# Graph attention over an 8192 x 8192 adjacency matrix: a new in-order schedule, stores behind the loads, and a rewritten ending

**Trace summary.** The page is one execution under the profiler, slowest core; times in us unless marked ns, Lnnn a source line. Parts: engine busy times, 40 slices in busy tenths (PEclk is TensorE's granted clock), DMA queues, the critical chain, the costliest instruction groups (busy, mean ns, idle before and its releaser), DMA issues. The chain is left out here.

```text
span 743.6 us, 11791 instructions
## 1 busy us (share of the span) xinstructions
PE 576.2 (77%) x3025; PEld 361.7 (49%) x3059; DVE 535.6 (72%) x2033; ACT 517.9 (70%) x418; POOL 435.1 (59%) x678
## 2 busy tenths in 40 slices
PE   0848897786887978787788788877778779867884
PEld 0414564553555555454445555554444455544573
DVE  1446788676778786878878877777777787866653
ACT  0756587676788786778788877777778887748211
POOL 2014566566677575757766665666666765646652
PEclk9987899799988897999988999999999998896655
DMA  8999999999999999999999999999999999995010
GB/s 356 322 427 430 423 421 423 428 419 417 422 399 420 414 429 426 424 428 427 426 426 428 426 427 428 427 425 429 426 427 427 429 424 426 426 375 236 22 30 15
DMA packets 34823, 285.57 MB, mean 384 GB/s; under 512 B 5881, under 2 KB 14225, under 8 KB 18417
## 3 DMA queue, kind: packets, MB, share of 16 engines
q1 hardware_dynamic: 20544, 272.64, 87.2%
q0 software_dynamic: 5120, 8.42, 3.2%
q10 hardware_dynamic: 9136, 4.26, 2.0%
HBM read 283.18 MB, written 4.19 MB: 386 GB/s over the span
## 5 line engine op out<-in xcount | busy, mean ns | idle before, releaser
L514 ACT ACTIVATE adj_squared<-adj_sb 128x4096 bf16<-128x4096 int32 x128 | 461.7, 3609 | 17.4 <-DMA adj_sb<-in_adj 16.8
L638 PE MATMUL fold<-adj_sb,bit_ident 128*128 128x512 bf16 x1023 | 300.7, 443 | 7.6 <-DMA adj_sb<-in_adj 4.6
L455 POOL DMA_INDIRECT nb<-in_x,index x160 | 165.7, 1036 | 100.9 <-issue 66.2
L638 PEld LDWEIGHTS fold<-adj_sb,bit_ident 128*128 128x128 bf16 x1024 | 109.2, 107 | 148.9 <-issue 57.6
L347 POOL TENSOR_SCALAR edge_row<-row_iota,edge_in 128x128 f32<-128x128 int32 x186 | 113.8, 623 | 0.3 <-DVE edge_in L913 0.3
L636 PE MATMUL fold<-col_no,ident_bf 128*128 128x512 bf16 x96 | 38.9, 405 | 92.6 <-DMA adj_sb<-in_adj 92.5
L435 POOL TENSOR_SCALAR empty_diag<-ident,counts 128x128 f32<-128x128 f32 x64 | 47.4, 745 | 106.1 <-PE x_att_ps L689 74.0
L852 DVE MAX8 top_map<-fold 128x8 f32<-128x512 f32 x128 | 87.8, 696 | 29.9 <-PE fold L638 28.2
L534 ACT ACTIVATE y_out<-y,shift,rstd 128x128 f32<-128x128 f32 x64 | 28.1, 486 | 96.4 <-POOL shift L426 96.4
L636 PEld LDWEIGHTS fold<-col_no,ident_bf 128*128 128x128 bf16 x128 | 15.9, 124 | 122.6 <-issue 100.2
L686 PE MATMUL x_att_ps<-spread,nb 128*128 128x128 f32 x384 | 68.1, 323 | 0.6 <-POOL spread L414 0.6
(11 more groups left out here) (107 smaller groups left out, 699.8 us busy)
## 6 DMA issues: line engine op xcount, KB each, us to landing
adj_sb<-in_adj SPq DMA_DIRECT2D x128, 2048.0 KB, 11.3
out<-y_out ACTq DMA_DIRECT2D x32, 128.0 KB, 13.6
nb<-in_x,index POOLq DMA_INDIRECT x160, 6.2
W_sb<-in_L_gnn_W ACTq DMA_DIRECT2D x1, 64.0 KB, 7.7
x_sb<-in_x SPq DMA_DIRECT2D x4, 0.5 KB, 17.6
a_sb<-in_L_gnn_a ACTq DMA_DIRECT2D x2, 0.5 KB, 15.1
```

The lines of the kernel that those rows point to most:

```text
L455: nc.gpsimd.indirect_dma_start(out=nb_of(j, g)[:, c, :], out_offset=None, in_=x[:, :], in_offset=bass.IndirectOffsetOnAxis(ap=index[:, g, ...
L514: nc.scalar.activation(adj_squared[:, h % 2, :], adj_sb[:, h % LOAD_SLOTS, :], ACT.Square, accum_out=half_sum[:, h:h + 1]).then_inc(square ...
L638: last = nc.tensor.matmul(fold[:, h % LOAD_SLOTS, :], bit_ident[:, b, :], adj_low[:, h % LOAD_SLOTS, b * FOLD:(b + 1) * FOLD, 0], start=Fa ...
```

**Old kernel.**

| | us |
|---|---|
| time, median of 3 runs | 744.22 (743.67 to 744.83) |
| the profiled execution's own time | 745.41 |
| span in its profile | 743.6 |
| PE busy (share of the span) | 576.2 (77%) |
| DVE busy | 535.6 (72%) |
| ACT busy | 517.9 (70%) |
| POOL busy | 435.1 (59%) |
| HBM read | 283.18 MB |
| HBM written | 4.19 MB |

**Reference program.**

```python
def _L0_gnn_ref(input, adj, W, a):
    h = input @ W                                  # x is 8192 x 128, W 128 x 128
    a1 = a[:D_OUT, 0]
    a2 = a[D_OUT:, 0]
    e = (h @ a1)[:, None] + (h @ a2)[None, :]
    e = jnp.where(e > 0, e, ALPHA * e)             # ALPHA = 0.2
    e = jnp.where(adj > 0, e, NEG)                 # adj is 8192 x 8192 int32, ones with p = 0.000244
    attention = jax.nn.softmax(e, axis=1)
    h_prime = attention @ h
    return jax.nn.elu(h_prime)

x = _layernorm(x + _L0_gnn_ref(x, adj, L0_gnn_W, L0_gnn_a), axis=-1)
```

**Modification.** The pieces of a step are put into another order on TensorE, VectorE and ScalarE, and on ScalarE `scale` is done for the pair five steps back rather than four. On VectorE `lists` comes right behind the last pick. The last two pairs run through the ordinary step on SyncE, TensorE, ScalarE and VectorE (on GpSimd `back1` does), and what then remains is written out anew. The result is kept in place in `x_sb`; ScalarE stores nothing, and SyncE stores 12, 12, 3 and then single pairs after its last load. In the ending the last two pairs multiply by W into the banks of `fold` and the last sum has a bank of its own, VectorE spreads their weights (`spread_weights(nc.vector, ...)`) and scales them, with one GpSimd operation (`late_factors`) between, and the count of bad rows is taken earlier. Definitions, waits and a fallback for bad rows that follow from this are left out below.

```diff
 @block.sync
...
-                for g in range(GROUPS):
-                    sp.wait_ge(out_stored[g], 16 * BODIES)
+                for lo, hi in STORES:      # (0, 12), (12, 24), (24, 27), (27, 28), (28, 29), (29, 30)
+                    sp.wait_ge(scaled, hi)
+                    nc.sync.dma_start(out_tiles[:, lo * PAIR:hi * PAIR, :], x_sb[:, lo * PAIR:hi * PAIR, :]
+                                      ).then_inc(out_stored, 16)
+                for k, (j, g) in enumerate((back1, final)):
+                    sp.wait_ge(late_scaled, k + 1)
+                    nc.sync.dma_start(out_tiles[:, tiles_of(j, g), :], x_sb[:, tiles_of(j, g), :]
+                                      ).then_inc(out_stored, 16)
+                sp.wait_ge(out_stored, 16 * (len(STORES) + 2))
...
 @block.gpsimd
...
+                def late_factors(j, g):
+                    hold(pool, late_ready, g + 1, pool_spare)
+                    nc.gpsimd.tensor_tensor(rstd[:, g, :], late_var[:, g, :], minus_half[:], ALU.pow
+                                            ).then_inc(late_norm, 1)
...
                 steps(pool, step)
-                norm_factors(*back5)
-                mark_empty(*back2)
-                tally(*back2)
-                gather(*back2)
-                spread_weights(*back3)
-                edges_to_rows(nc.gpsimd, *back2)
-                tally(*back1)
-                edges_to_rows(nc.gpsimd, *back1)
+                step(*back1)
                 norm_factors(*back4)
                 mark_empty(*back1)
+                tally(*back1)
                 gather(*back1)
-                spread_weights(*back2)
+                edges_to_rows(nc.gpsimd, *back1)
+                spread_weights(nc.gpsimd, *back2)
                 tally(*final)
+                gather(*final)
+                mark_empty(*final)
                 norm_factors(*back3)
-                gather(*final)
-                spread_weights(*back1)
                 norm_factors(*back2)
-                mark_empty(*final)
-                spread_weights(*final)
-                norm_factors(*back1)
-                norm_factors(*final)
+                late_factors(*back1)
+                late_factors(*final)
...
 @block.scalar
                 def step(i, g):
-                    now, p1, p2, p3, p4 = (stage(i, g, k) for k in range(5))
+                    now, p2, p3, p5 = (stage(i, g, k) for k in (0, 2, 3, 5))
+                    if p5:
+                        scale(*p5)
                     square_half(*now, 0)
                     square_half(*now, 1)
-                    if p4:
-                        scale(*p4)
-                        store(*p4)
+                    square_half(*now, 2)
                     if p3:
                         copy_sums(*p3)
-                    square_half(*now, 2)
                     if p2:
                         exp_weights(*p2)
                     square_half(*now, 3)
...
+                step(*back1)
+                step(*final)
                 scale(*back4)
...
+                exp_weights(*back1)
                 copy_sums(*back2)
                 exp_elu(*back2)
...
                 copy_sums(*back1)
                 exp_elu(*back1)
+                scale(*back3)
+                exp_weights(*final)
+                scale(*back2)
                 copy_sums(*final)
                 exp_elu(*final)
...
 @block.tensor
                 def step(i, g):
                     now, p1, p2, p3 = (stage(i, g, k) for k in range(4))
                     fold_half(*now, 0)
-                    fold_half(*now, 1)
-                    fold_half(*now, 2)
                     if p1:
                         count_starts(*p1)
+                    fold_half(*now, 1)
                     if p3:
                         sum_neighbours(*p3)
                     if p1:
                         fill_edges(*p1)
                     if p2:
                         send_scores(*p2)
+                    fold_half(*now, 2)
+                    fold_half(*now, 3)
                     if p3:
                         times_W(*p3)
-                    fold_half(*now, 3)
                     if p2:
                         send_shares(*p2)
...
                 steps(pe, step)
-                fold_half(*back1, 0)
...
+                step(*back1)
+                step(*final)
                 count_starts(*final)
-                keep_warm(6)
+                keep_warm(8)
                 fill_edges(*final)
+                send_scores(*back1)
                 sum_neighbours(*back2)
-                send_scores(*back1)
+                send_shares(*back1)
                 times_W(*back2)
-                send_shares(*back1)
-                keep_warm(4)
+                sum_neighbours(*back1)
+                times_W(*back1)
+                keep_warm(8)
                 send_scores(*final)
-                sum_neighbours(*back1)
+                keep_warm(8)
                 send_shares(*final)
-                times_W(*back1)
-                keep_warm(2)
-                sum_neighbours(*final)
-                times_W(*final)
                 pe.wait_ge(bad_counted, 1)
                 nc.tensor.matmul(misc[0:1, 0:1], n_bad_f[:], ones[:, 0:1], start=True, stop=True
                                  ).then_inc(bad_summed, 1)
+                keep_warm(4)
+                sum_neighbours(*final)
+                times_W(*final)
...
 @block.vector
                 def step(i, g):
...
                     if p4:
                         finish(*p4)
-                    pick(*now, 0)
                     if p1:
                         route(*p1)
                     if p2:
                         neighbour_scores(*p2)
+                    pick(*now, 0)
                     if p1:
                         indices(*p1)
+                    pick(*now, 1)
                     if p2:
                         scores(*p2)
-                    pick(*now, 1)
-                    if p2:
                         weights(*p2)
                     pick(*now, 2)
                     pick(*now, 3)
+                    lists(*now)
                     if p2:
                         edge_weights(*p2)
-                    lists(*now)
...
+                step(*back1)
+                step(*final)
                 fresh_steps()
-                pick(*back1, 0)
...
                 route(*final)
+                neighbour_scores(*back1)
+                indices(*final)
+                scores(*back1)
+                weights(*back1)
                 finish(*back3)
...
+                edge_weights(*back1)
+                spread_weights(nc.vector, *back1)
                 dve.wait_ge(spread_ready, count(*back2))
                 edges_to_rows(nc.vector, *final)
...
                 neighbour_scores(*final)
+                count_bad()
                 scores(*final)
                 weights(*final)
                 edge_weights(*final)
+                spread_weights(nc.vector, *final)
+                finish(*back2)
                 finish(*back1)
+                keep_count()
+                scale_late(*back1)
                 finish(*final)
+                scale_late(*final)
```

More of the change, by code:

```diff
@@ L256, in graph_attention @@
         gathered = [sem(f"gathered{g}") for g in range(GROUPS)]
[L257 removed]
+        out_stored = sem("out_stored")
+        x_again = sem("x_again")
         iotas_ready = sem("iotas_ready")
@@ L281, in graph_attention @@
         norm_ready = sem("norm_ready")
+        late_ready = sem("late_ready")
+        late_norm = sem("late_norm")
+        late_scaled = sem("late_scaled")
         scaled = sem("scaled")
@@ L331, in steps @@
                     step(i, g)
+        STORES = [(0, 12), (12, 24), (24, GROUPS * BODIES - 5)] + [(GROUPS * BODIES - k, GROUPS * BODIES - k + 1)
+                                                                   for k in (5, 4, 3)]
+        x_back = adj_sb[:, 2:4, :].bitcast(fp32).rearrange("p s (t c) -> p (s t) c", c=D)
         final = (BODIES - 1, GROUPS - 1)
@@ L335, in graph_attention @@
         is_final = lambda j, g: isinstance(j, int) and (j, g) == final
+        is_late = lambda j, g: isinstance(j, int) and (j, g) in (back1, final)
+        in_pair = lambda bank: bank.rearrange("p (t c) -> p t c", c=256)
+        h_of = lambda j, g: in_pair(fold[:, g, :]) if is_late(j, g) else h_ps
+        x_att_of = lambda j, g: in_pair(fold[:, 2, :]) if is_final(j, g) else x_att_ps
+        tiles_of = lambda j, g: bass.ds(j * BODY + g * PAIR, PAIR)
         nb_of = lambda j, g: nb[:, GROUPS if is_final(j, g) else g, :, :]
@@ L349, in edges_to_rows, with spread_weights @@
             last_one.then_inc(edge_row_made, 1)
+        def spread_weights(eng, j, g):
+            spare = pool_spare if eng is nc.gpsimd else dve_spare
+            hold(eng, edge_w_ready, count(j, g), spare)
+            if not (first(j) and g == 0):
+                hold(eng, summed, count(j, g) - 1, spare)
+            for t in range(PAIR):
```

(115 more changed lines are left out.)

91 lines of the change are left out of this document (9 added, 82 removed).

**Estimate beforehand.** The prediction took the load stream as the bound until the last landing, then a serial chain. Its terms summed as 744.2 - 10 (stores) - 5 (stalls) - 12 (lists and folds) = 717 us, range 707 to 728.

**After the run.** Change in run time: -2.8%.

| | before | after |
|---|---|---|
| time, median (lowest to highest), us | 744.44 (743.67 to 744.83) | 723.52 (722.39 to 725.23) |
| ratio, 95% interval | | 0.9716 (0.9689 to 0.9744) |
| span in the profile, us | 743.6 | 722.3 |
| VectorE busy, us | 535.6 | 484.7 |

The change makes the kernel faster by 2.8%, 20.9 us. It lies 6.5 us above the predicted 717 us and inside the range of 707 to 728. A run more than 1.5% above the fastest of its kernel counts as slow; in what follows this holds for three of the ten runs of the kernel with the lists moved, whose median is over all ten, while every ratio is from fast runs alone.

What follows compares the result with a forecast made beforehand.

Steps and rivals of the forecast that it cites:

- That the load stream sets the time until the last landing, and the ending after it: Whole kernel: loads at about 427 GB/s bind until the last landing; then a serial chain, 48.6 us from last fold to end.
- Stores out of the stream, 10 us: Loading: about 28 of 32 stores fall under the loads, 13 us by packet time, 8.6 by bytes; taken as 10 us.
- Stalls of the old ending, 5 us: Slices 36 and 37 lack 52 and 191 GB/s; steady order for the last two steps saves about 5 us of stalls.
- the two terms on the landing: End of loading: 10 us from stores leaving the load stream and 5 us from stalls in the last two steps.
- The old landing, put at 679.6 us: Kernel before, slice 37: 236 of 427 GB/s in an 18.6 us slice puts the last landing near 669 + 10.3 = 679.6 us.
- the rate near 427 GB/s nearly throughout: Kernel before, loading: about 427 GB/s nearly throughout, falling only in slice 36 (375) and slice 37 (236).
- Folds and lists behind the last landing, 12 us: After the last landing: in steady order fold 3 follows by about 3 us, against 15.4 before, saving 12 us.
- The ending stays about as it was: After the last fold, 48.6 us: savings of 3 to 4 us, which spare products may cancel; deferred stores end under the chain.
- The spare products ahead of the last score products: Ending: keep_warm(8) ahead of send_scores and send_shares may cost as much as the 3 to 4 us saved there.
- The way to a slower time, a step that holds a slot too long: Steady step: load slot held 1 us beyond the 20.6 us step; over 29 steps 746 us; chance of slower 0.04.

**Why the direction and the ending were right, and the last landing came 6 us later than forecast.**

**What made the gain.** The kernel is faster by 20.9 us because its load stream now runs full at 427 GB/s without the stores, and because the last half is folded 2.4 us after it has landed, not 12.1 us. In the trace the first is worth 12.2 us (last landing at 670.7, before at 682.9) and the second 9.7. The largest single condition is the place of the lists: with them moved behind edge_weights and nothing else changed, the kernel took 742.8 us, a ratio of 0.9946 in place of 0.9716, 17 us of the gain. TensorE then stood 45 us in 200 before its count of starts, with the change 3 us, and the rate fell to 404 and 423 GB/s. Stores put back among the loads cost 7.5 us by the ratios (731.5 us), TensorE's old order 3.7 us (729.0 us), with overlapping intervals, but with a last fold that ended 3.3 us later. These parts overlap and don't add. ScalarE's new order and VectorE's other moves were not tried alone.

**That the load stream sets the time until the last landing, and the ending after it**: right. The three variants of the changed kernel whose last half landed 6 us or more later took 731.5 to 742.8 us.

**Stores out of the stream, 10 us**: right in mechanism. With 27 of the 32 stores put back alone, the last half was waited for 8.9 us longer, and by bytes at 427 GB/s it is 8.3 us. What the prediction left out is the condition: with the stores behind the loads but all three engines in the old order, the kernel took 740.9 us, and the stream ran at 411 to 421 GB/s between 360 and 600 us. The kernel before moved 427 there with its stores; they are 131 KB in a step of about 20.6 us, an estimate of 6 GB/s, so all else ran at about 421, and the old order gave it no more when the stores were gone. The room that the stores leave has to be used by engines that keep up.

**Stalls of the old ending, 5 us**: the step that failed, by size. The hole is there, 4.7 us of missing bytes between 666 and 674 us; ScalarE made it, which stood 9.94 us ahead of a square for an older pair's norm factors. But with the hole closed and the stores left among the loads (the kernel before, its last two pairs through its own ordinary step) the last half landed at 679.2 us instead of 682.9, 3.7 us earlier; and of the 12.2 us by which the change moved the landing, the stores account for 8.9, which leaves 3.3 for the hole and all else. A stream without a hole ends in a tail: with the stores back among the loads the full rate ended near 675.5 us while the last half landed only at 679.6. Behind the hole, the last half took just 8.8 us from issue to landing. So the two terms on the landing were forecast at 15 us and measured 12.2.

**The old landing, put at 679.6 us**: misread by 3.3 us. The prediction took it from the mean rate of the slice that begins at 669 us, as if the stream ran full from there until it stopped. But the hole reaches to 674 us, and the last half landed at 682.9. The forecast for the new landing was thus 679.6 less 15, 664.6 us; it came at 670.7, 6 us later: 3.3 us by the old landing, 2.8 by the two terms. The prediction also had the rate near 427 GB/s nearly throughout, and put nothing for the rest. Between 180 and 260 us it was 415, 2 us of loading, and the change runs there at 427. The four kernels with TensorE's old order had 415 to 418 there and the four with the new one 425 to 427, so the sag goes with that order; why it sets in there stays open.

**Folds and lists behind the last landing, 12 us**: measured 9.7 (12.1 to 2.4 us). The last fold follows its landing by the 3 us forecast or less; the old distance was counted as 15.4 us from the landing misread above. When the kernel before ran its last two pairs through its own ordinary step, the last fold ended 10.3 us earlier as well, but the time fell only to 741.9 us, because the pieces left over then ran serially and took 54.1 us from the last fold, not 48.6.

**The ending stays about as it was**: right in sum, 49.2 us for 48.6, but in part by luck, since the cost of the serial order stood in no term. The new arithmetic saves about what the serial order of the pieces costs (49.2 us against the 54.1 of the serial ending with the old arithmetic; the pieces' order differs too, so this isn't a clean measurement). The spare products ahead of the last score products were on the chain, as feared: without them the chain was 1.8 us shorter there, and the score products took 1.26 us as against 1.25. The time went to 721.3 us, with overlapping intervals.

**The way to a slower time, a step that holds a slot too long**: it didn't happen. With the moves that the prediction feared, routing ahead of the first pick and folds 2 and 3 back to back, the stream ran at 427 GB/s. A step too long for the new load time is real, but the other order makes it: both variants of the changed kernel with the lists behind edge_weights had it, one at 742.8 and one at 740.9 us.

My two theories on the order during the experiments fell as well: first that it doesn't matter to the rate, then that TensorE's order makes the difference. TensorE's old order alone left the rate at 427. Why the runs with late lists spread from 735 us upwards, and whether deferring the stores alone would have helped the kernel before, was not tried.

**What to carry to other kernels.**

When transfers are taken out of a full stream, look at once at what the engines need for one step: the gain comes only if the step's chain is shorter than the new, shorter load time. Put the work that another engine waits for ahead of the work that releases a third engine: the lists were late less by their wait than by what edge_weights set free on GpSimd beside them. And an ending written in plain order has to save by its arithmetic what the hand-made interleaving had hidden.

**What the runs showed of the hardware.**

**VectorE held up by GpSimd.** In the kernel after this costs time on the chain of the ending. VectorE's two comparisons of 320 elements took 3.17 us; the same two took 0.68 us in steps of the kernel before, and 1.22 us in the ending of the changed kernel without one group of spare products. The row on VectorE:

```profile
678.86 3.17 DVE L885 TENSOR_SCALAR below_end<-edge_no,counts 128x320 f32<-128x320 f32 x2
```

GpSimd in the same time:

```profile
676.67 3.59 POOL L359 TENSOR_SCALAR edge_row<-row_iota,edge_in 128x128 f32<-128x128 int32 x6
680.24 1.61 POOL L375 TENSOR_TENSOR spread<-edge_row,edge_w 128x384 f32<-128x384 f32 x2
```

The pair ends at 682.03, just behind GpSimd's spread at 681.85; the subtraction in the late lists ended at 545.34, just behind a spread at 545.28. The Trainium skill's page "SBUF — State Buffer", section "Who interferes with whom", says that VectorE and GpSimd share a pair of ports as an exclusive lock, and that a VectorE operation with two inputs in SBUF contends with a GpSimd operation that reads SBUF; the trace agrees for the subtraction, which has two such inputs, with 2.23 us in place of 0.19. Which of two operations had issued first can't be read from their starts here.

**A transfer engine that ends late.** With the stores back among the loads, the full rate ended near 675.5 us and the last half was awaited until 679.6. Between 677 and 679.6 us the queue of the loads moved four packets in 4.4% of the time of 16 engines, less than one engine's share; gathers that began at 677.4 took 7.5%. The Trainium skill's page "DMA: Bandwidth & Descriptors", section "Latency and other measured facts", says that two of the sixteen engines are usually slower than the others in traces; the trace agrees in that the end of a load hung on few engines, here on less than the share of one; the views don't name them.

**Stores alone are slow.** Behind the loads, the kernel after moves its stores with full engines at a lower rate than the loads' 427 GB/s:

```profile
674.00:676.00 2.00, 0.64 (x8) 0.52 (x4) 1.73 (x11) 1.43 (x5) 1.39 (x3) 1.00 1.02 286
678.00:680.00 2.00, 2.00 (x7) 0.90 (x8) 1.65 (x5) 0.00 (x0) 2.00 (x4) 0.58 1.05 310
680.00:682.00 2.00, 1.75 (x5) 0.29 (x2) 2.00 (x1) 0.00 (x0) 2.00 (x4) 0.57 0.25 76
```

They end near 681 us, some 15 us after the first of them, where the prediction counted 10. The span ends 41 us later, and no piece of its chain waits for them.
